# Gated delta-rule attention and mixture of experts: block products of 64 columns, and the output formed transposed

## What was changed

Phases 0 and 1 form 64 columns of stationary instead of 96, with the operands exchanged, so that the block products come out transposed. VectorE now takes U32 from PSUM by a transpose (before, ScalarE copied it), and ScalarE takes the two Y blocks that VectorE transposed. D0 and D1 are stored with the opposite sign. In phase 7 D is the stationary operand, so that O comes out as values by steps, and phase 8 is gone. O is gated without the norm of q, which is applied where the projected output is added to `xacc`. The squares of O are taken over both value heads at once on ScalarE, added over heads on VectorE (`add_heads`), summed over the 128 values by products with a column of ones (`square_sums`) and scaled with 1/|q|^2 (`add_squares`). The stream has one more slot at its end.

```diff
...
                     if ct == 0:
                         wait(pe, lo_kq, it.n, 1)
                         wait(pe, b_ln, it, 0)
+                        if it.at(-5).live:
+                            wait(pe, o_sum, it.at(-5), 1)
                     else:
                         wait(pe, kq_cv, it, 1)
                     project(bank[0], wkq, 1 - ct, it).then_inc(kq_pe.sem, 1)
...
                         return
                     if vt == 0:
                         wait(pe, lo_z, it.n, 1)
+                        if it.at(-2).live:
+                            wait(pe, o_sum, it.at(-2), 1)
                         if it.at(3).live:
                             wait(pe, kq_cv, it.at(3), 2)
                         elif it.at(2).live:
...
                     wait(pe, a_ab, it, 4)
                     wait(pe, y_3, it, bi)
                     for m in range(4):
-                        ins = mm(bank[5][0:96, m * 64:m * 64 + 64], a_units(it)[:, 4 * bi + m, BLK:P],
-                                 even_blocks(units(X, it, bi)[:, m, :]), start=True, stop=True)
+                        ins = mm(bank[5][0:64, m * 64:m * 64 + 64], units(X, it, bi)[:, m, 0:64],
+                                 blocks_of(a_units(it)[:, 4 * bi + m, :], 1), start=True, stop=True)
                     ins.then_inc(ph0.sem, 1)
 
                 def phase1(it, bi):
...
                         return
                     wait(pe, u_32, it, 2 * bi + 2)
                     for m in range(4):
-                        ins = mm(bank[5][0:96, m * 64:m * 64 + 64], units(Y, it, bi)[:, m, BLK:P],
-                                 U32b[:, m, :], start=True, stop=True)
+                        ins = mm(bank[5][0:64, m * 64:m * 64 + 64], U32b[:, m, :],
+                                 blocks_of(units(Y, it, bi)[:, m, :], 1), start=True, stop=True)
                     ins.then_inc(ph1.sem, 1)
 
                 def phase2(it, bi):
                     if not it.live:
                         return
-                    wait(pe, x_10, it, 3 * bi + 3)
+                    wait(pe, x_10, it, bi + 1)
                     for m in range(4):
                         ins = mm(bank[5][64:P, m * 64:m * 64 + 64], a_units(it)[:, 4 * bi + m, 64:P],
-                                 units(X, it, bi)[:, m, 0:64], start=True, stop=True)
+                                 blocks_of(units(X, it, bi)[:, m, :], 0), start=True, stop=True)
                     ins.then_inc(ph2.sem, 1)
 
                 def phase3(it, bi):
                     if not it.live:
                         return
                     wait(pe, u_64, it, bi + 1)
+                    wait(pe, y_10, it, 2 * bi + 2)
                     for m in range(4):
                         ins = mm(bank[5][0:64, m * 64:m * 64 + 64], U64b[:, m, :], units(Y, it, bi)[:, m, 64:P],
                                  start=True, stop=True)
...
                     if not it.live:
                         return
                     wait(pe, d_1, it, bi + 1)
-                    wait(pe, op_ev, it, bi)
+                    wait(pe, op_ev, it, 2 * bi)
                     for v in range(2):
-                        mm(bank[4][:, v * P:(v + 1) * P], AB[:, 2 * batch(it, bi) + v, 0:P],
-                           D0[:, bi, v * P:(v + 1) * P], start=True, stop=True)
-                    for v in range(2):
-                        mm(bank[4][:, (2 + v) * P:(3 + v) * P], AB[:, 2 * batch(it, bi) + v, P:2 * P],
-                           D0[:, bi, v * P:(v + 1) * P], start=True, stop=False)
-                        ins = mm(bank[4][:, (2 + v) * P:(3 + v) * P], AB[:, 2 * batch(it, bi) + v, 4 * P:5 * P],
-                                 D1[:, v * P:(v + 1) * P], start=False, stop=True)
+                        mm(bank[4][:, v * S:(v + 1) * S], D0[:, bi, v * P:(v + 1) * P],
+                           AB[:, 2 * batch(it, bi) + v, 0:S], start=True, stop=False)
+                        ins = mm(bank[4][:, v * S + P:(v + 1) * S], D1[:, v * P:(v + 1) * P],
+                                 AB[:, 2 * batch(it, bi) + v, 4 * P:5 * P], start=False, stop=True)
                     ins.then_inc(ph7.sem, 1)
 
-                def phase8(it, bi):
-                    if not it.live:
-                        return
-                    wait(pe, c_ev, it, 2 * bi + 2)
-                    for v in range(2):
-                        for c in range(2):
-                            ins = nc.tensor.transpose(bank[4][:, v * S + c * P:v * S + (c + 1) * P],
-                                                      core[:, c, v * P:(v + 1) * P], ident[:, :])
-                    ins.then_inc(ph8.sem, 1)
+                def square_sums(it, z_after):
+                    if not it.live:
+                        return
+                    wait(pe, o_two, it, 2)
+                    if z_after.live:
+                        wait(pe, z_ev, z_after, 1)
+                    for t in range(4):
+                        ins = mm(bank[0][:, 8 + t:9 + t], OS[:, t // 2, (t % 2) * P:(t % 2 + 1) * P], onesc[:, :],
+                                 start=True, stop=True)
+                    ins.then_inc(o_pe.sem, 1)
 
                 def project_out(it, bi):
                     if not it.live:
...
                     before, i1, i2, i3 = it.at(-1), it.at(1), it.at(2), it.at(3)
                     phase0(it, 0)
                     phase4(before, 1)
-                    phase8(before, 0)
                     step1(i2, 0)
 
                     phase1(it, 0)
...
 
                     phase4(it, 0)
                     phase0(it, 1)
-                    phase8(before, 1)
                     v_transpose(i1, 0)
                     v_tile(i1, 1)
 
...
 
                     phase7(it, 0)
                     phase3(it, 1)
+                    square_sums(before, it)
                     kq_sums(i3, it)
 
                 run_stream(slot)
...
                     wait(act, b_ln, it, 1)
                     wait(act, r_1, it.at(-4), 2)
                     a(nk[:, s4], lns[:, 1, s4], ACT.Exp, scale=0.5).then_inc(b_nk.sem, 1)
+                    wait(act, op_ev, it.at(-4), 4)
                     a(rq[:, s4], lns[:, 0, s4], ACT.Exp, scale=-0.5).then_inc(b_rq.sem, 1)
+                    wait(act, o_rq, it.at(-4), 1)
+                    a(rq2[:, s4], lns[:, 0, s4], ACT.Exp, scale=-1.0).then_inc(b_rq.sem, 1)
 
                 def decays(it, bi):
                     if not it.live:
...
                     a(zs[:, vt, it.s * 512:(it.s + 1) * 512], bank[vt][:, :], ACT.Silu, scale=1.0 / W_SCALE)\
                         .then_inc(z_ev.sem, 1)
 
-                def take_u32(it, bi):
-                    if not it.live:
-                        return
-                    wait(act, ph1, it, bi)
-                    wait(act, ph0, it, bi + 1)
+                def take_y10(it, bi):
+                    if not it.live:
+                        return
+                    wait(act, ph1, it, bi + 1)
+                    yu = units(Y, it, bi)
                     ps = bank[5][:, 0:256].rearrange("p (m k) -> p m k", m=4)
-                    for r, o in ((0, 0), (64, BLK)):
-                        a(U32b[r + BLK:r + 2 * BLK, :, o:o + BLK], ps[r:r + BLK, :, o:o + BLK], ACT.Copy, scale=-1.0).then_inc(u_32.sem, 1)
+                    for r in (BLK, 0):
+                        if r == 0:
+                            wait(act, x_10, it, bi + 1)
+                        a(yu[2 * r:2 * r + BLK, :, 2 * r + BLK:2 * r + 64], ps[r:r + BLK, :, r:r + BLK], ACT.Copy)\
+                            .then_inc(y_10.sem, 1)
 
                 def take_u64(it, bi):
                     if not it.live:
                         return
                     wait(act, ph3, it, bi)
                     wait(act, ph2, it, bi + 1)
-                    a(U64b[64:P, :, :], bank[5][64:P, 0:256].rearrange("p (m k) -> p m k", m=4), ACT.Copy, scale=-1.0)\
+                    a(U64b[64:P, :, :], bank[5][64:P, 0:256].rearrange("p (m k) -> p m k", m=4), ACT.Copy)\
                         .then_inc(u_64.sem, 1)
 
                 def take_y3(it, bi):
...
                         return
                     wait(act, ph7, it.at(-1), bi + 1)
                     wait(act, ph4, it, bi + 1)
-                    a(D0[:, bi, :], bank[7][:, 0:2 * P], ACT.Copy).then_inc(d_0.sem, 1)
+                    a(D0[:, bi, :], bank[7][:, 0:2 * P], ACT.Copy, scale=-1.0).then_inc(d_0.sem, 1)
 
                 def take_d1(it, bi):
                     if not it.live:
                         return
                     wait(act, ph7, it, bi)
                     wait(act, ph6, it, bi + 1)
-                    a(D1[:, :], bank[7][:, 0:2 * P], ACT.Copy).then_inc(d_1.sem, 1)
-
-                def take_core(it, bi):
-                    if not it.live:
-                        return
-                    wait(act, b_rq, it, 1)
-                    wait(act, ph8, it, bi)
```

(81 more changed lines are left out.)

## The program it belongs to

```python
# x: 8 sequences x 256 steps x 256; 16 key heads, 32 value heads, 128 wide
qkvz = einsum('bsh,ph->bsp', x, W_qkvz)
q, k, v = silu(conv4(q, k, v)); q, k = l2norm(q), l2norm(k)
beta = sigmoid(b); g = -exp(A_log) * softplus(a + dt_bias)
def step(state, ts):                 # for each sequence and value head
    state = state * exp(g_t)
    delta = b_t * (v_t - k_t @ state)
    state = state + outer(k_t, delta)
    return state, q_t @ state
core = scan(step)
core = core * rsqrt(mean(core * core) + EPS) * (1 + norm_w) * silu(z)
out  = einsum('bsv,hv->bsh', core, W_out)
```

## Where the time went without the edit

| | |
|---|---|
| median of 3 executions | 2380.71 us (2372.6 to 2381.66) |
| the profiled execution, its span | 2371.66 us, 2369.9 us |
| TensorE (PE) busy | 2148.0 us, 91% |
| VectorE (DVE), ScalarE (ACT), GpSimd (POOL) busy | 1405.1, 1378.8, 1293.5 us |
| PE busy in 40 slices of the span, tenths | 2569999999999999999999999999999999995894 |
| granted TensorE clock in the same slices, tenths | 8679999999999999999999999999999999997997 |

### One profiled run, no edit

One profiled execution on the slowest core, in us unless ns is written; L12 is line 12 of the kernel. 1 busy time (PEld: TensorE's weight loads), 2 busy tenths in 40 slices (PEclk: granted clock), 3 DMA queues, 4 the chain that ended last, 5 costly groups with the idle time before them and its releaser, 6 DMA issues. The chain is left out here.

```text
span 2369.9 us, 43348 instructions
## 1 busy us (share of the span) xinstructions
PE 2148.0 (91%) x13764; PEld 1631.6 (69%) x13764; DVE 1405.1 (59%) x2557; ACT 1378.8 (58%) x3307; POOL 1293.5 (55%) x4298
## 2 busy tenths in 40 slices
PE   2569999999999999999999999999999999995894
PEld 1247777777777777777777777777777777774473
DVE  5346666666666666666666666666666666654211
ACT  3356666666666666666666666666666666642121
POOL 1175666566565665666655665666666666640202
PEclk8679999999999999999999999999999999997997
DMA  1222222222222222222222222222222222113124
GB/s 41 87 62 47 55 57 52 55 57 59 57 52 59 57 48 58 53 63 53 56 54 56 49 52 58 59 50 59 57 54 57 50 61 55 46 21 109 54 86 130
DMA packets 267378, 138.86 MB, mean 59 GB/s; under 512 B 214832, under 2 KB 233232, under 8 KB 267024
## 3 DMA queue, kind: packets, MB, share of 16 engines
q1 hardware_dynamic: 239760, 64.79, 12.4%
q10 hardware_dynamic: 25856, 67.11, 10.1%
q0 software_dynamic: 1536, 4.20, 0.6%
HBM read 110.62 MB, written 25.43 MB: 57 GB/s over the span
## 5 line engine op out<-in xcount | busy, mean ns | idle before, releaser
L1225 POOL TENSOR_TENSOR tmpL<-AL,XL 128x60 f32<-128x60 f32 (+24 forms) x1984 | 556.4, 280 | 587.8 <-DMA AL<-a_blocks 437.3
L1229 POOL TENSOR_TENSOR XL<-XL,tmpL 128x60 f32<-128x60 f32 (+24 forms) x1984 | 574.8, 290 | 155.3
L1024 DVE SCALAR_TENSOR_TENSOR cbuf<-bank,ckq,cbuf 128x510 f32<-128x510 f32 (+2 forms) x384 | 286.7, 747 | 98.1 <-ACT cbuf L773 88.8
L1024 DVE SCALAR_TENSOR_TENSOR cbuf<-bank,cv,cbuf 128x510 f32<-128x510 f32 (+2 forms) x384 | 286.1, 745 | 18.8 <-ACT cbuf L800 8.1
L1108 DVE STREAM_TRANSPOSE X<-Y 32x256 f32<-32x256 f32 x192 | 83.3, 434 | 336.7 <-DMA Y<-x_blocks 332.6
L614 PE MATMUL bank<-wo,zs 128*128 128x256 f32 x1024 | 245.7, 383 | 1.1 <-DVE zs L1081 0.9
L1019 DVE TENSOR_TENSOR AB<-E,bank 128x1024 f32<-128x1024 f32 (+1 forms) x256 | 231.7, 946 | 5.9 <-PE bank L511 3.6
L773 ACT ACTIVATE cbuf<-bank,ckq 128x512 f32<-128x512 f32 x128 | 87.8, 686 | 240.2 <-PE bank L415 228.3
L415 PE MATMUL bank<-xnT,wkq 128*128 128x512 f16 x768 | 191.1, 386 | 15.4 <-DVE cbuf L1024 13.4
L614 PEld LDWEIGHTS bank<-wo,zs 128*128 128x128 f32 x1024 | 184.8, 190 | 21.3 <-issue 1.5
L415 PE MATMUL bank<-xnT,wz 128*128 128x512 f16 (+1 forms) x816 | 197.2, 379 | 1.7 <-issue 1.7
(11 more groups left out here) (183 smaller groups left out, 4403.8 us busy)
## 6 DMA issues: line engine op xcount, KB each, us to landing
GB<-g_rows ACTq DMA_DIRECT2D x64, 512.0 KB, 4.8
AL<-a_blocks ACTq DMA_DIRECT2D x64, 512.0 KB
a_blocks<-AB SPq DMA_DIRECT2D x256, 32.0 KB, 1.7
x_blocks<-XL SPq DMA_DIRECT2D x64, 128.0 KB, 5.8
Y<-x_blocks SPq DMA_DIRECT2D x256, 32.0 KB, 2.1
AB<-in_W SPq DMA_DIRECT2D x12, 352.0 KB, 3.9
wst<-in_Wkq SPq DMA_DIRECT2D x16, 256.0 KB, 2.6
wst<-in_Wv SPq DMA_DIRECT2D x16, 256.0 KB, 2.5
```

The lines of the kernel that those rows point to most:

```text
L1024: ins = v_.scalar_tensor_tensor(out=c, in0=ps[:, :, 0:S - d], scalar=taps[:, 3 - d:4 - d], in1=c, op0=ALU.mult, op1=ALU.add)
L1225: g_.tensor_tensor(t, a_blk[:, j, j + 1:BLK].unsqueeze(1).to_broadcast([P, k, m]), XL[:, r, 0:k, j].unsqueeze(2).to_broadcast([P, k, m]), ...
L1229: ins = g_.tensor_tensor(o, o, t, ALU.subtract)
```

## On the chip

Change in run time: +1.7%.

The changed kernel takes 2417.49 us (median of 4 executions, 2414.49 to 2424.68) against 2379.72 us for the kernel before. The ratio on record is 1.0174, 95% interval 1.0148 to 1.0199: slower by 1.7%, about 41 us (the two medians by themselves lie 37.8 us apart). The prediction had 2350 us and a range up to 2410 us.

A forecast was written before the change was run, and what follows sets the result against it. TensorE's nearly unbroken work and the chain it feeds were taken to set the slot together; 0.6 us less and 0.5 us less, against a 0.3 us wait, net 0.4 to 0.5 us over 64 slots, about 30 us: 2350 us, 2275 to 2410.

The forecast's parts named there:

- TensorE does about 0.6 us less: TensorE's work in each slot: transposes and narrower stationaries taken off, products with ones put on, about 0.6 us less.
- The transposes cost 0.85 us and half of that: Two groups of TensorE transposes removed: the first, in the slow stretch and chain, costs 0.85 us, the second 0.43 us.
- A wait of some 0.3 us for the second batch: Before the second batch's output products, TensorE waits some 0.3 us for VectorE's transposes, sum over heads and gating.
- the way to the other side: VectorE's series before the output products costs TensorE over 1 us a slot; then 2430 us; slower by over 0.5%: 0.25.
- The products with ones lie at the slot's end, where TensorE waits anyway: Four products with ones add about 0.91 us a slot on TensorE, at the slot's end, where it waits anyway.
- The chain over two slots shortens by about 1 us, 0.5 us a slot: Key projections, lane loads, inversion, transfers and diagonal transposes, spanning two slots, shorten by about 1 us, 0.5 us a slot.
- TensorE's clock falls a second time: In the slower case, two new waits before the output products make TensorE's clock fall a second time; then 2430 us.
- ScalarE's relief: ScalarE gets lighter in the changed kernel, but bounds nothing; no size given.

## Afterwards

### Why the prediction was wrong

The cause. The change makes the kernel slower by 1.7% (2417.49 us against 2379.72 us) because, in each of the 64 slots of the stream, it puts two new things on TensorE's path that together outweigh the transposes it takes off. The four products with a column of ones a slot, added alone to the kernel before, cost 1.51% (36 us). The wait of TensorE for VectorE in the second batch, where the transposes of U32, the sum over heads and the gating now queue behind three convolution taps, costs 1.56% (37 us): that came back when these operations were put ahead of the taps, with all work kept. The transposes taken off were worth 1.99% (47 us): so much did the reordered kernel lose when transposes of a constant were put back at their old places. Either cost taken away brings the kernel level with the kernel before: without the waits it took 2386.3 us (ratio 1.0018), without three of the four products 2381.69 us (0.9997); without both it is faster (2356.77 us, 0.9879).

These figures leave 0.66% (about 16 us) to the rest of the change. The four make one path from the kernel before to the changed one, so they add up by construction, and another order would give other shares: three of the four products taken off the changed kernel gave 1.77%. With the intervals of the runs, some 0.25 to 0.5% each, the 0.66% is at the edge of what can be told from nothing. In the trace TensorE's stretch of the second batch is 0.25 us a slot longer, 16 us, with the transposes back and no wait for VectorE (4.68 us against 4.43 us). That fits, but no run takes it apart.

Point by point:

- "TensorE does about 0.6 us less" a slot was the step that failed. The sum took off 0.85 + 0.43 us of transposes and 0.2 us for the narrower stationaries, and put on 0.91 us of products with ones, each at its length. By the runs the transposes were worth 0.74 us a slot, the products cost 0.56 us, and the rest of the change, the narrower stationaries in it, cost some 0.25 us where 0.2 us were to be saved. On that balance TensorE gains nothing, and the waits for VectorE, 0.58 us a slot in time, came on top.
- "The transposes cost 0.85 us and half of that" read their lengths well (0.84 and 0.49 us when they were put back) and took them for their worth. This is the largest term that was mis-sized: 85 us of products were worth 47 us. Between the profiles without and with them, the stretch from the norms' products to the next slot's phase 0, which holds the wait for VectorE's diagonal transposes, takes 2.81 us and 2.37 us: 0.44 us a slot came back as a longer wait. And at the slot's start, 0.84 us of transposes lengthened the stretch up to the output products by only 0.55 us: with them there the products of k and q took 2.26 us, without them 2.51 us. This fits other products moving into the stretch at half clock when the transposes leave it; it was not tested.
- "A wait of some 0.3 us for the second batch" was mis-sized. The mechanism was named rightly, as was the way to the other side: transposes, sum over heads and gating in series on VectorE, over 1 us a slot in two waits. Measured: 0.48 us for U32 and 0.64 us for the gated output, 1.12 us a slot, of which half was paid in time. What the prediction did not name is what stands ahead of these operations in VectorE's order: in the trace the taps ended at 1001.9 us, 2 us after phase 0 had given its data, while the U32 copy that ScalarE used to make, beside the taps, was done 0.9 us before its use. The Trainium skill, "PSUM — Partial Sum Buffer", section "Engine vs sequencer instructions", says that the queues of these engines are strict FIFO; the trace agrees, with transposes whose data was there at 999.9 us and that began at 1001.96 us, as the taps ended.
- "The products with ones lie at the slot's end, where TensorE waits anyway" failed too, though less came of it: the prediction set them at their whole length in TensorE's sum and at nothing in the chain. The wait there, for the diagonal transposes, was 0.9 us a slot on the mean (45.3 us in some 50 slots) and came in 30 of them. The products lasted 0.92 us a slot; with them added to the kernel before, the stretch with the wait became only 0.44 us shorter, and the slot's start behind it took 0.29 us longer. 36 of 58 us were paid.
- "The chain over two slots shortens by about 1 us, 0.5 us a slot" did not set the time. In the changed kernel the wait at the end of that chain had nearly gone (7.5 us in some 50 slots) while the slot was longer: TensorE's own sequence set it. The chain shows as soon as TensorE gets shorter: 47.1 us of wait with the reordering, 60.7 us with three of four products gone too. So what a piece of TensorE's work was worth depended on how much wait was left: the products cost 36 of 58 us where the kernel had the wait to fill, and three of them gave back 42 of 43 us in the changed kernel, which had almost none.
- "TensorE's clock falls a second time", part of the case against, did not happen: behind the two waits phase 1 took 0.68 us for its eight records, as in the kernel with no wait there, and the granted clock stayed at 1.00 over the 8 us from the output products on, in all 60 slots.
- ScalarE's relief, 119 us of busy time, was rightly set at nothing as far as the waits show. VectorE's 96 us more did not matter as a sum either (62% busy), but by the place where they stand.

### What to carry to other kernels

An operation moved to another engine can cost by where it lands in that engine's program order, more than by its length or the engine's busy share, as the transposes of U32 did here: before moving one, read from the timeline what the new engine does between the moment the data is there and the moment it is needed, and put short operations that feed the busiest engine ahead of long ones that don't. Where two limits are nearly level, as TensorE's sequence and the chain of inverses here, a wait in the profile is not free room for new work, and work taken away can come back as wait: put its worth between nothing and its length, and test by adding the work to the old kernel or putting it back into the new one.

### What the runs showed of the hardware that was not expected

A product with a single moving column is not cheap: eight f32 records of 128x1 behind a 128-column weight load took 0.91 us from start to start, eight records of transposes with 128 columns 0.88 us. The Trainium skill, "TensorE: Matmul & The Clock Gate", section "Back-to-back issue gap", says that spacing in a stream of loads and products is set by both; the trace agrees: with 128-column weights the records start 112 ns apart with one moving column and 109 to 112 ns apart with 128, and with 64-column weights, 64 columns moving, 59 ns apart (medians within a group, changed kernel).

TensorE's clock fell to the lower of its two levels, 1.2 GHz, in slots without any idle time before it: in the kernel before 24 of 62 slots began without a wait, and in 18 of them it fell in their first 8 us. In one of these, two stretches of the kernel before, behind each other (length, busy time of the engines, granted clock, DMA share, GB/s); ahead of them TensorE ran 16 records of one column and, without a gap, those of 64 columns of phase 0:

```profile
993.34:994.99 1.65, 1.65 (x19) 1.65 (x18) 0.70 (x4) 1.58 (x5) 1.32 (x5) 1.00 0.00 0
994.99:998.60 3.61, 3.61 (x14) 2.35 (x13) 0.69 (x2) 3.56 (x11) 2.85 (x10) 0.53 0.43 73
```

From the granted clock of the stretches between phase 3 of the second batch and the output products, 45 slots of each kernel, the time at half clock in a slot is 4.3 us in the kernel before and 4.3 us in the changed one, 5.0 us in the kernel before with the products with ones added, and 3.6 us in the changed kernel with three of four products left out (length times twice the missing share of the clock). It is 4.7 us with the reordering alone, 4.2 us with both edits and 5.2 us with the transposes put back. In each of the three pairs that differ in the products the time at half clock goes with them, by 0.5 to 0.8 us, so a part of their price seems to be paid behind them; these are single executions. Why the clock falls there was not tried.
